# Head attentions that start on four batches' queries, with weight steps spread over units

## The edit

In attention 2, Z's first half is normalised before the statistics of the second half. In both attentions the first unit's scores are issued once four batches' queries are there; the second half's transposes, copies and product come behind them (in attention 6 inside unit 0, with its normalisation). The first values product and division move ahead of the next unit's scores and maxima. In attention 2 the weight steps on VectorE are put behind units 0, 2 and 3, ScalarE's Abs and Relu behind units 0 and 1, and GpSimd computes the key blocks of attention 6 before and after the first weight step instead of behind the weight rounding. The transposes of WF2 and WIN and their copies move from attention 2's end to the end of stage 4, in place of filler. WF1's transposes and a function table load are issued earlier, and the numbers of filler products change. The weights' formulas are unchanged. The diff, cut:

```diff
# GpSimd
+            block_keys(H3, KT3, KB3, hmask3, s_kb3, 4, range(0, HB))
             eng.wait_ge(s_wf2_scale, 2)
             eng.wait_ge(s_x_ready, XR[2])
             v.tensor_tensor(blocks(W2N), WF2[:, :, :], spread(w2i), ALU.mult).then_inc(s_wf2_n, 1)
+            block_keys(H3, KT3, KB3, hmask3, s_kb3, 4, range(HB, B))
...
-            block_keys(H3, KT3, KB3, hmask3, s_kb3, 4)
...
# ScalarE
...
+            nc.scalar.preload_act_table(ACT.Exp)
             for g in range(2):
...
-                for g in range(2):
-                    z_transposed(l, g)
+                def inputs(g):
+                    eng.wait_ge(s_zt_psum, ZTN[l] + g + 1)
+                    evac(half(ZT, g), cols((TB[0], OB[1])[g]), s_zt)
+
+                def queries(g):
                     eng.wait_ge(s_qt_psum, 2 * (l // 4) + g + 1)
+                    src = cols((TB[0], OB[1])[g])
                     if qbias is not None:
                         eng.wait_ge(s_act_step, 1)
-                        act(half(QT, g), cols(TB[g]), ACT.Identity, bias=qbias, scale=qscale).then_inc(s_qt, 1)
+                        act(half(QT, g), src, ACT.Identity, bias=qbias, scale=qscale).then_inc(s_qt, 1)
                     else:
-                        act(half(QT, g), cols(TB[g]), ACT.Copy, scale=qscale).then_inc(s_qt, 1)
-
+                        act(half(QT, g), src, ACT.Copy, scale=qscale).then_inc(s_qt, 1)
+
+                inputs(0)
+                queries(0)
                 if l == 2:
-                    eng.wait_ge(s_wf2_n, 1)
-                    act(W2A, W2N, ACT.Abs, scale=4194304.0).then_inc(s_wf2_abs, 1)
-                    eng.wait_ge(s_wf2_abs, 1)
-                    act(W2A, W2A, ACT.Relu, bias=minus_rh[:, 0:1]).then_inc(s_wf2_abs, 1)
+                    inputs(1)
+                    queries(1)
                 for k in range(hd.units + 2):
                     n = units_before + k
...
+                    if k == 0 and l == 6:
+                        inputs(1)
...
                         for i, (k0, k1) in enumerate(GROUPS):
+                            if k == 0 and l == 6 and i == 2:
+                                queries(1)
                             eng.wait_ge(s_a_t, 3 * n + i + 1)
                             evac(PTT[:, k % 2, k0:k1, :], cols(TB[(3 * n + i) % 2], count=k1 - k0), s_a_te)
-
-            nc.scalar.preload_act_table(ACT.Exp)
+                    if l == 2 and k == 0:
+                        eng.wait_ge(s_wf2_n, 1)
+                        act(W2A, W2N, ACT.Abs, scale=4194304.0).then_inc(s_wf2_abs, 1)
+                    if l == 2 and k == 1:
+                        eng.wait_ge(s_wf2_abs, 1)
+                        act(W2A, W2A, ACT.Relu, bias=minus_rh[:, 0:1]).then_inc(s_wf2_abs, 1)
...
-            def weights_f2():
-                eng.wait_ge(s_wf2_psum, 1)
-                evac(WF2T[:, 0:4, :], cols(SBK[0]), s_wf2t)
-                eng.wait_ge(s_wf2_psum, 2)
-                evac(WF2T[:, 4:6, :], cols(SBK[1], count=2), s_wf2t)
+            def silu_table():
                 nc.scalar.preload_act_table(ACT.Silu)
-            attention(2, H1, float(H1.e) ** -0.5, bq1s[:, 0:1], bv1[:, 0:1], 0, early_f1, weights_f2)
-
-
-            eng.wait_ge(s_wf2_psum, 3)
-            eng.wait_ge(s_pads, 1)
-            evac(WD2T[:, 0:2, :], cols(SBK[2], count=2), s_wf2t)
-            evac(WD2T[0:96, 2, :], SBK[2][0:96, 2 * P:3 * P], s_wf2t)
-            eng.wait_ge(s_win_psum, 1)
-            evac(WINT[:, :, :], cols(SBK[3]), s_wint)
+            attention(2, H1, float(H1.e) ** -0.5, bq1s[:, 0:1], bv1[:, 0:1], 0, early_f1, silu_table)
...
             less_mean(5, 0)
+            eng.wait_ge(s_wf2_psum, 1)
+            evac(WF2T[:, 0:4, :], cols(SBK[2]), s_wf2t)
+            eng.wait_ge(s_wf2_psum, 2)
+            evac(WF2T[:, 4:6, :], cols(SBK[3], count=2), s_wf2t)
             f4_abs(0, HB * P // 16)
             less_mean(5, 1)
+            eng.wait_ge(s_wf2_psum, 3)
+            eng.wait_ge(s_pads, 1)
+            evac(WD2T[:, 0:2, :], cols(OB[0], count=2), s_wf2t)
+            evac(WD2T[0:96, 2, :], OB[0][0:96, 2 * P:3 * P], s_wf2t)
             z_transposed(5, 0)
+            eng.wait_ge(s_win_psum, 1)
+            evac(WINT[:, :, :], cols(OB[1]), s_wint)
             f4_abs(1, HB * P // 16)
...
# VectorE
...
                 tt(half(X, g), half(TMP, g), half(X, g), ALU.add).then_inc(s_x_ready, 1)
+                if g == 1:
+                    normalise(2, 0)
                 stats_of(2, g, XR[1] + g + 1)
...
                 for k in range(-1, hd.units + 2):
+                    if k == 1:
+                        divide(0)
                     if k + 1 < hd.units:
                         maxima_and_differences(k + 1)
+                        between(k + 1)
                     if k == hd.units:
                         first_half()
-                    if 1 <= k <= hd.units:
+                    if 2 <= k <= hd.units:
...
-            normalise(2, 0)
-            normalise(2, 1)
-
             eng.wait_ge(s_ld_f2, 80)
             step(absmax(w2a, WF2[:, :, :]))
-            settle()
...
+            normalise(2, 1)
+
+            def weights_between(u):
+                if u == 0:
+                    settle()
+                    step(ts(w2s, w2a, 1.0 / 6.0, 1e-12, ALU.mult, ALU.max))
+                    settle()
+                    v.reciprocal(w2i, w2s).then_inc(s_wf2_scale, 1)
+                    ts(w2m, w2s, -1.0, None, ALU.mult).then_inc(s_wf2_scale, 1)
+                    eng.wait_ge(s_tbo_psum, 1)
+                    ts(tbo[:, :], OB[0][:, 0:P], tg[:, 7:8], None, ALU.mult).then_inc(s_tbo, 1)
+                if u == 2:
+                    eng.wait_ge(s_winr, 1)
+                    step(absmax(wina[:, :], WINT[:, :, :]))
+                    eng.wait_ge(s_ld_f3, 112)
...
+                if u == 3:
...
+            eng.wait_ge(s_wf2_q, 1)
             inner1(0)
...
             normalise(6, 0)
             added5(1)
-            normalise(6, 1)
+
+            def second_inputs(u):
+                if u == 0:
+                    normalise(6, 1)
...
# TensorE
...
-            keep_busy(6, SBK[2])
+            keep_busy(3, SBK[2])
+            eng.wait_ge(s_wf1_code, 1)
+            eng.wait_ge(s_zct0, 2)
+            for k in range(3):
+                for c in range(4):
+                    last = tr((TBb[0], TBb[1], SBK2b)[k][:, c * P:(c + 1) * P], WF1c[:, 4 * k + c, :], identb[:, :])
+                last.then_inc(s_wf1_psum, 1)
             eng.wait_ge(s_v, 3)
...
+                    if g + c > 0:
+                        keep_busy(2, SBK[3])
                     eng.wait_ge(s_h_code, 3 * g + c + 1)
...
+                qn = 2 * (l // 4)
+
+                def inputs(g):
+                    transpose_z(l, g, HB * (2 * l + g + 1), banks=(TB[0], OB[1]))
+
+                def queries(g):
+                    eng.wait_ge(s_zt, ZTN[l] + g + 1)
+                    mm((TB[0], OB[1])[g][:, :], wq, half(ZT, g).rearrange("p b t -> p (b t)"),
+                       start=True, stop=True).then_inc(s_qt_psum, 1)
+
                 eng.wait_ge(s_kt, 4)
-                if l == 6:
-                    keep_busy(8, SBK[1])
                 if l == 2:
                     eng.wait_ge(s_v, 4)
                     eng.wait_ge(s_wf1t, 3)
-                for g in range(2):
-                    transpose_z(l, g, HB * (2 * l + g + 1))
-                    eng.wait_ge(s_zt, ZTN[l] + g + 1)
-                    mm(TB[g][:, :], wq, half(ZT, g).rearrange("p b t -> p (b t)"), start=True, stop=True).then_inc(s_qt_psum, 1)
+                    inputs(0)
+                queries(0)
                 eng.wait_ge(kname, B)
                 if l == 2:
                     eng.wait_ge(s_x_ready, XR[2])
                     mm(OB[0][:, 0:P], ones[0:1, :], bout[:, :], start=True, stop=True).then_inc(s_tbo_psum, 1)
-                qn = 2 * (l // 4)
                 def scores(u):
...
                         eng.wait_ge(s_a_exp, 2 * n + min(t, 1) + 1)
-                        if u == 0:
-                            eng.wait_ge(s_qt, qn + 2)
+                        if l == 6 and u == 0 and t == 2:
+                            queries(1)
                         if 3 * n + t >= 2:
...
+                    if u >= hd.units - 2:
+                        keep_busy(2, OB[0])
...
                 scores(0)
-                keep_busy(10, OB[1])
+                if l == 2:
+                    inputs(1)
+                    keep_busy(5, TB[1])
+                    queries(1)
+                    keep_busy(6, TB[1])
+                else:
+                    keep_busy(15, TB[1])
                 for k in range(hd.units + 2):
+                    if k == 1:
+                        apply_values(0)
                     if k + 1 < hd.units:
                         scores(k + 1)
-                    if k == 0:
-                        keep_busy(5, OB[1])
+                    if l == 6 and k == 0:
```

(91 more changed lines are left out.)

## The program it belongs to

```python
x = x + tanh(g_xattn[0]) * L0_xattn(layernorm(x), ctx)   # one head
x = x + tanh(g_ffn[0])   * L0_ffn(layernorm(x))          # 8-bit codes
x = x + tanh(g_xattn[1]) * L1_xattn(layernorm(x), ctx)   # 8 heads, biases
x = x + tanh(g_ffn[1])   * L1_ffn(layernorm(x))          # ternary weights
x = x + tanh(g_xattn[2]) * L2_xattn(layernorm(x), ctx)   # trilinear similarity
x = x + tanh(g_ffn[2])   * L2_ffn(layernorm(x))          # fp4 blocks of 16
x = x + tanh(g_xattn[3]) * L3_xattn(layernorm(x), ctx)   # 16 heads
x = x + tanh(g_ffn[3])   * L3_ffn(layernorm(x))          # 8-bit weights, 16-bit codes

# a head attention
q, k, v = x @ Wq + bq, ctx @ Wk + bk, ctx @ Wv + bv      # per head of width e
out = softmax(q k^T / sqrt(e)) v @ Wo + bo
```

## Where the time went without the edit

| | value |
|---|---|
| median of three runs | 274.61 us (271.99 to 278.3) |
| the profiled execution's own time | 274.79 us |
| its span | 273.0 us |
| TensorE busy | 226.8 us (83%) |
| VectorE busy | 195.8 us (72%) |
| ScalarE busy | 136.2 us (50%) |
| GpSimd busy | 69.7 us (26%) |
| mean granted TensorE clock | 0.937 |

### Profiler output for the unedited kernel

One profiled execution on the slowest core, in us unless ns is written; L12 is line 12 of the kernel. 1 busy time (PEld: TensorE's weight loads), 2 busy tenths in 40 slices (PEclk: granted clock), 3 DMA queues, 4 the chain that ended last, 5 costly groups with the idle time before them and its releaser, 6 DMA issues. The chain is left out here.

```text
span 273.0 us, 4056 instructions
## 1 busy us (share of the span) xinstructions
PE 226.8 (83%) x1439; PEld 156.8 (57%) x1439; DVE 195.8 (72%) x531; ACT 136.2 (50%) x246; POOL 69.7 (26%) x96
## 2 busy tenths in 40 slices
PE   6895976846998977797998858877899988998895
PEld 3663733523578824454875748452467868864365
DVE  3979599998465689976488898573747875447782
ACT  7548755576444976933415424233544465230930
POOL 4104040166998330043034122321000001013000
PEclk9999797799799999999999977999979999579999
DMA  7465022022220000000000000000000000000002
GB/s 191 100 166 164 2 25 25 2 12 16 15 14 1 2 0 0 0 2 1 2 0 0 4 0 0 0 2 0 1 0 2 0 0 2 0 2 0 0 1 77
DMA packets 25850, 5.70 MB, mean 21 GB/s; under 512 B 17788, under 2 KB 25574, under 8 KB 25830
## 3 DMA queue, kind: packets, MB, share of 16 engines
q1 hardware_dynamic: 25830, 5.45, 10.2%
HBM read 4.23 MB, written 0.52 MB: 17 GB/s over the span
## 5 line engine op out<-in xcount | busy, mean ns | idle before, releaser
L686 ACT ACTIVATE HQ<-TB 128x512 f32<-128x512 f32 (+1 forms) x36 | 17.8, 524 | 31.8 <-PE TB L1935 30.8
L558 POOL TENSOR_SCALAR veps<-meanvar 128x4 f32<-128x4 f32 x12 | 3.3, 273 | 117.4 <-DVE meanvar L1046 117.4
L1267 DVE TENSOR_REDUCE mxu<-SB 128x8 f32<-128x616 f32 x24 | 18.1, 795 | 19.5 <-PE SB L1922 19.5
L1722 PE MATMUL SB<-identb 128*128 128x512 bf16 x109 | 30.1, 411 | 0.9 <-ACT H L1007 0.9
L1953 PEld LDWEIGHTS OB<-VC,HQ 128*128 128x128 f32 x240 | 29.3, 200 | 2.0 <-issue 2.0
L1953 PE MATMUL OB<-VC,HQ 128*128 128x27 f32 (+2 forms) x240 | 29.3, 276 | 0.8 <-ACT HQ L686 0.8
L1722 PE MATMUL OB<-identb 128*128 128x512 bf16 x97 | 27.2, 426 | 2.2 <-POOL identb L552 2.2
L1935 PE MATMUL TB<-ident,SP 128*128 128x128 f32 x120 | 19.2, 296 | 3.4 <-ACT HQ L686 3.4
L1935 PEld LDWEIGHTS TB<-ident,SP 128*128 128x128 f32 x120 | 14.9, 154 | 6.8 <-issue 6.6
L1722 PEld LDWEIGHTS SB<-identb 128*128 128x128 bf16 x109 | 11.4, 106 | 11.7 <-issue 3.2
L1273 DVE TENSOR_TENSOR SP<-SB,mxu 128x616 f32<-128x616 f32 x24 | 18.0, 790 | 0.0
(11 more groups left out here) (356 smaller groups left out, 516.5 us busy)
## 6 DMA issues: line engine op xcount, KB each, us to landing
X<-in_x SPq DMA_DIRECT2D x2, 256.0 KB, 3.5
C<-in_ctx SPq DMA_DIRECT2D x1, 308.0 KB
WF<-in_L_ffn_w_gate SPq DMA_DIRECT2D x2, 128.0 KB, 2.7
WF<-in_L_ffn_w_up SPq DMA_DIRECT2D x2, 128.0 KB, 2.5
WF<-in_L_ffn_w_gate SPq DMA_DIRECT2D x1, 256.0 KB, 2.7
WF<-in_L_ffn_w_up SPq DMA_DIRECT2D x1, 256.0 KB, 3.2
WF<-in_L_ffn_w_down SPq DMA_DIRECT2D x1, 256.0 KB, 3.8
WIN<-in_L_ffn_W_in SPq DMA_DIRECT2D x1, 256.0 KB
```

Of the source, the lines that this page charges most:

```text
L686: act(dst, src, ACT.Copy).then_inc(name, 1)
L1267: step(v.tensor_reduce(most(i), hd.piece_of_scores(SB4, i), AX.X, ALU.max))
L1722: mm(bank_[:, :], identb[:, :], identb[:, :].unsqueeze(1).to_broadcast([P, 4, P]), start=True, stop=True)
```

## Expected

Both head attentions were taken to start as a serial line through TensorE, ScalarE and VectorE, with later units at a fixed beat. Sum: 274.6 - 4.2 + 0.8 + 0.3 = 271.5, rounded to 271.3 us, range 267.2 to 275.0.

## Measured

The edit cost 3.6% of the run time.

The changed kernel took 282.92 us, median of 4 runs (281.63 to 283.53); the kernel before took 275.9 us beside it (4 runs, 271.99 to 278.3). The ratio is 1.036, with a 95% interval of 1.030 to 1.042: slower. The profiled run, 281.63 us with a span of 279.8, had a mean granted clock of 0.915 (before: 0.937).

What follows compares the result with a forecast made beforehand.

Steps and rivals of the forecast that it cites:

- Attention 6's entry: Start of attention 6: first copy near 181.7 us and first maximum near 185.2 instead of 190.06, 4.9 us earlier.
- The later units: Attention 6: second half's steps inside unit 0, earlier first values product and two more filler pairs give back about 0.7 us.
- Attention 2's early start: Start of attention 2: first maximum near 61.5 us instead of 64.73, first copy of probabilities near 67 instead of 71.88.
- GpSimd's rounding, delayed by the moved Relu: Attention 2: Relu moves to about 75.4 us, so GpSimd's guard, needed before the last division, starts near 92.2 instead of 90.03.
- Attention 2 at +0.8: Attention 2's net: early gain of about 3 us is lost at GpSimd's guard, counted as +0.8 us.
- The third feed-forward (stage 5) at +0.3: Third feed-forward: takes four weight copies on ScalarE, mostly in its waits, +0.3 us.
- The way to slower: Rearranged starts: TensorE's clock falls and later GpSimd rounding holds the second feed-forward; about 278 us, chance 0.06.

## Afterwards

### Why the prediction was wrong

The main cause of the slower kernel is that small VectorE steps on weights, moved between the units of the third stage's head attention, ran beside GpSimd's rounding and waited out its operations, 5.55 us in three of them, in front of the second of that attention's four divisions. TensorE stood idle 5.74 us and then ran at half clock, which cost another 3.9. With filler products in that wait the hold stayed and the kernel took 275.2 us, 1.004 of before: so the hold used up the forecast gain, and the low clock made the kernel slower than before. With the same steps in the same places, but issued one element at a time and one of them on ScalarE, the kernel took 271.1 us instead of 282.9.

The prediction was 271.3 us (its terms add up to 271.5), with a range of 267.2 to 275.0; 282.92 lies outside. By its steps:

- Attention 6's entry, 4.9 us earlier: right. From Z to the first maximum it took 5.92 us instead of 10.84. The later units were to give back 0.7; an estimate from two runs is 1.2. From the first maximum to the last division the new order took 47.51 us at full clock (with the VectorE steps put back ahead), the old one 47.53 with only the spread added, but there one unit took 6.25 us at low clock where the next took 5.06, so about 46.3 without that. In the changed kernel the stretch took 53.06, with 13.6 us of half clock inside.
- Attention 2's early start: right. Counted from the last update of X ahead of it, the first maximum came 3.75 us earlier (3.2 forecast) and the first copy of probabilities 4.2 (4.9 forecast).
- GpSimd's rounding, delayed by the moved Relu, was to delay the lower limit that GpSimd computes behind it (the guard, near 92.2 us) and VectorE waits for ahead of the last division: right as a mechanism. GpSimd was done with the rounding at 93.16. In the changed kernel this bound nothing, as VectorE was later still (GpSimd idled 2.40 us ahead of the guard). With the hold gone VectorE did wait for it, 6.26 us with the steps put back ahead and 3.83 with the other forms.
- Attention 2 at +0.8: this step failed. It counted GpSimd's delay as the only cost of the spread and priced the VectorE steps behind units 2 and 3 at nothing. They cost 7.05 us between the first and the second division (15.32 us there, 8.27 with them put back ahead): 5.55 of hold and 1.5 net for their own work. With the clock behind, attention 2 lost 8.5 us net instead of 0.8. With the steps in other forms, and so without the hold, it lost 1.3.
- The third feed-forward (stage 5) at +0.3: nothing. From Z in stage 4 to Z of attention 6 it took 56.29 us before and 56.25 with the steps put back ahead, both at a mean clock of 0.94.
- The way to slower, given a chance of 0.06, a clock that falls in the rearranged starts with GpSimd later still: true in part. From the last update of X to the first division of attention 2 the clock fell to 0.50 for stretches, and the changed kernel took 19.3 us where the same code took 16.3 in the run with filler behind it. But with the steps in other forms the clock fell there too (0.73 from X to the first maximum, 18.6 us to the first division) and that kernel took 271.1 us. The fall that goes with the slower kernel is the one behind VectorE's hold, and in that kernel the rounding's own lateness bound nothing.

That the kernel with the other forms came to 271.1 us, next to the 271.3 predicted, is partly luck: 1.6 us of its gain lie ahead of attention 2, where its clock was 1.00 and before's 0.91, which no term of the sum held.

The sign was in the trace of before:

```profile
61.16 2.10 POOL L615 TENSOR_TENSOR H<-WF,f4i 128x1120 f32<-128x1120 f32 x1 [0.81 <-DVE f4m L1313]
...
62.29 0.99 DVE L1319 TENSOR_SCALAR wins<-wina 128x4 f32<-128x4 f32 x1
...
63.19 0.16 DVE L1320 TENSOR_SCALAR wouts<-wouta 128x4 f32<-128x4 f32 x1
```

The operation on wins took 0.99 us and the one on wouts behind it, of the same shape, 0.16; the first ended at 63.28, and GpSimd's operation of 61.16 ended at 63.26. A long duration of a tiny operation that ends with another engine's was there to be read, and the change moved these operations into a stretch where GpSimd hardly pauses (busy 5.72 of the 5.80 us from 81.60 to 87.40).

The Trainium skill's page "SBUF — State Buffer", section "Who interferes with whom", states that VectorE and GpSimd share one pair of SBUF ports, that `tensor_scalar` in a two-port mode or an operation with two SBUF inputs beside a GpSimd operation that reads SBUF contends with GpSimd for it, and that the later one is blocked for the whole of the other's instruction. The traces agree: the ends of the held tiny operations match GpSimd's within 0.02 us. Not held were a reduction (0.68 us at 61.58 in the trace of before, beside the operation of 61.16), the maxima read from PSUM (1.47 at 78.55 in the changed kernel, beside the operation of 78.34) and the one-element `tensor_scalar` forms. By that rule the step that failed could have been priced.

The Trainium skill's page "TensorE: Matmul & The Clock Gate", section "HAM oscillation — how this bites in real kernels", tells of kernels in which waiting lets the clock drop, so that the work behind it starts slowly. The trace agrees here: idle for 5.74 us, then 0.51 of the clock over 9.3 us, and 9.88 instead of 13.81 us for the rest of the attention when filler stood in the wait.

What stays open: the changed kernel also had low clock at the start of attention 2, in stage 4 (140.9 to 147.7 us) and in attention 6 (216.0 to 229.6), and lost about 3, 2.3 and 5.5 us there against the kernels made from it that had the highest clock in the same code. That is more than the 4.9 us won at attention 6's entry. All four runs each of the changed kernel and of the one with the spread alone took 281.2 us or more, so dips of this size may go with the late attention 2. But some came in the faster runs too (stages 4 and 5 took 57.9 us at 0.91 without the rounding), and no run isolates what sets them.

### What to carry to other kernels

When steps of one engine are moved into a stretch, look at what the other engines do there (here GpSimd beside VectorE), and price the steps by their duration beside that work, not alone; in these traces a tiny operation that took microseconds and ended with GpSimd's was a wait that the profile showed as busy time. Where such a step must stay, its form can be changed (here one element at a time, or another engine). And a wait in front of TensorE is to be priced twice, by its length and by the clock behind it: here 5.55 us of hold brought 3.9 us more.

### What the runs showed of the hardware

- In the changed kernel a `tensor_scalar` of two elements was held 1.89 us beyond its 0.16; one of a single element, beside a running GpSimd operation, took 0.27. A reciprocal of four elements took 0.15 beside one.
- An operation of one element with two SBUF inputs is held as well. In the changed kernel's last stage, and likewise before (1.75 us), on VectorE and GpSimd:

```profile
253.13 2.35 POOL L679 TENSOR_TENSOR A<-X,tbo 128x1024 f32<-128x1024 f32 x1 [1.28 <-issue]
...
253.76 1.74 DVE L1686 TENSOR_TENSOR pm<-gm,pm 128x1 f32<-128x1 f32 x1
```

  It ends at 255.50, GpSimd's at 255.48, and the chain of waits that ends last runs through it; no run tried to free it.
- The clock moved the time of the same code. In the changed kernel and the four runs made from it, the stretch from the span's start to the X update ahead of attention 2 took 51.5 us at a mean clock of 1.00 and 54.0 at 0.91, and attention 6 from its first maximum to its last division 47.5 us at 1.00 and 53.1 at 0.87.
